# One memory for one-hots and strip ring, and the second layer's first sum begun in the fused stage

### Which function is being tuned?

```python
# layer i of the graph network; norm[e] = dinv[row[e]] * dinv[col[e]]
h = x @ W[i]
msg = h[row] * norm[:, None]
h = jax.ops.segment_sum(msg, col, num_segments=n) + b[i]
mu = jnp.mean(h, axis=-1, keepdims=True)
var = jnp.mean((h - mu) ** 2, axis=-1, keepdims=True)
h = (h - mu) * jax.lax.rsqrt(var + LN_EPS) * gamma[i] + beta[i]
x = jax.nn.relu(h)
...
def step(h, _):                       # 30 times
    h = h + 0.01 * jnp.tanh(h)
    h = h * jax.nn.sigmoid(h)
    h = _layernorm(h, ln_w, ln_b)
    h = jnp.einsum('bsc,dc->bsd', h, W) + b
    return (h, None)
```

### What does the change do?

The ring of strips is allocated before the fused stage, and the one-hots, with a few small tiles, become slices of it. Two accumulators are kept from the fused stage into the layers. SyncE loads the first two strips at the end of the fused stage, once the last one-hot product is done, and `counted_layers` no longer loads them. In slots T+1 to T+4 of the fused pipeline TensorE does 16, 28, 1 and 1 multiplications of the second layer's first sum; the remaining three are done in `counted_layers`. The skipped path gets four multiplications by zero that close the open accumulator.

```diff
@@ -604,29 +604,43 @@
             v.scalar_tensor_tensor(variance(t), tiny[:, 1:2], 1.0 / D, tiny[:, 2:3], ALU.mult, ALU.add)\
              .then_inc(stat_ch, 1)
 
+        strips = sb(h_stack, "strips", [P, RING, T * P], F16)
+        c_loaded = [sem(f"c_loaded{r}") for r in range(RING)]
+        acc = [ps(h_stack, f"acc{r}", [P, 512]) for r in range(2)]
+        PRELOADED = 2
+
+        def load_strip(sp, t, r):
+            sp.dma_start(strips[:, r, :],
+                         count_tab[bass.ds(t, 1), :, :].rearrange("a p m -> p (a m)")).then_inc(c_loaded[r], 16)
+
         FIRST = 2
 
         shares = [0] * FIRST + [T // (NG - FIRST) + (1 if j < T % (NG - FIRST) else 0) for j in range(NG - FIRST)]
         assert sum(shares) == T
         with ExitStack() as ph:
-            key_rel = sb(ph, "key_rel", [P, 2, WPT, WC], F16)
-            key_f = sb(ph, "key_f", [P, WPT, WC])
-            src_row = sb(ph, "src_row", [P, 2, WPT, WC], F16)
-            first_key = sb(ph, "first_key", [P, WPT])
-            hot_key = sb(ph, "hot_key", [P, WPT, KEYS, WC], F16)
-            hot_src = sb(ph, "hot_src", [P, 2, WPT, P, WC], F16)
+            n_key, n_src = WPT * KEYS * WC, 2 * WPT * P * WC
+            assert n_key + n_src <= RING * T * P
+            hots = strips[:, :, :].rearrange("p r m -> p (r m)")
+            hot_key = hots[:, 0:n_key].rearrange("p (j e c) -> p j e c", j=WPT, c=WC)
+            hot_src = hots[:, n_key:n_key + n_src].rearrange("p (u j e c) -> p u j e c", u=2, j=WPT, c=WC)
+            rest_f = hots[:, n_key + n_src:RING * T * P].bitcast(F32)
+            xt = rest_f[:, 0:KC * P].rearrange("p (c e) -> p c e", c=KC)
+            n_key_f = WPT * WC
+            key_f = rest_f[:, KC * P:KC * P + n_key_f].rearrange("p (j c) -> p j c", c=WC)
+            rest_h = rest_f[:, KC * P + n_key_f:].bitcast(F16)
+            key_rel = rest_h[:, 0:2 * n_key_f].rearrange("p (u j c) -> p u j c", u=2, c=WC)
+            src_row = rest_h[:, 2 * n_key_f:4 * n_key_f].rearrange("p (u j c) -> p u j c", u=2, c=WC)
+            first_key = rest_h[:, 4 * n_key_f:4 * n_key_f + 2 * WPT].bitcast(F32)
             strip = sb(ph, "strip", [P, 2, T, P], F16)
             counts = sb(ph, "counts", [P, 2, NG + 1])
             counts_sum = sb(ph, "counts_sum", [P, NG + 1])
             low = sb(ph, "f_low", [P, D])
             total = sb(ph, "f_total", [P, D])
             xr = sb(ph, "f_xr", [P, D])
-            xt = sb(ph, "f_xt", [P, KC, P])
             tiny = sb(ph, "f_tiny", [P, 4])
             part_sum = sb(ph, "part_sum", [P, 1])
             flags = sb(ph, "flags", [1, 2])
             win_ps = [ps(ph, f"win_ps{i}", [P, GW, 512]) for i in range(2)]
-            acc = [ps(ph, f"f_acc{i}", [P, 512]) for i in range(2)]
             xt_ps = ps(ph, "f_xt_ps", [P, 512])
             h_ps = ps(ph, "f_h_ps", [P, 512])
             total_ps = xt_ps[:, 0:2]
@@ -645,8 +659,14 @@
                             sp.wait_ge(keys_made, (k - 1) * 3)
                             load_edges_sp(sp, k, u)
                     pipeline(sp, T, 2, 2, stage)
+                    sp.wait_ge(win_done, T * NG)
+                    for r in range(PRELOADED):
+                        sp.wait_ge(strip_stored[r], 16)
+                        load_strip(sp, r, r)
                     sp.wait_ge(strip_stored[0], 16 * ((T + 1) // 2))
                     sp.wait_ge(strip_stored[1], 16 * (T // 2))
+                    for r in range(PRELOADED):
+                        sp.wait_ge(c_loaded[r], 16)
...
@@ -813,6 +833,15 @@
                                 for c in range(KC):
                                     last = nc.tensor.transpose(xt_ps[:, c * P:(c + 1) * P], xr[:, c * P:(c + 1) * P], ident[:, :])
                                 last.then_inc(x_turned, 1)
+                        if isinstance(k, int) and k >= T + 1:
+                            first, end = ((0, 16), (16, T - 5), (T - 5, T - 4), (T - 4, T - 3), (T - 3, T - 3))[k - T - 1]
+                            for s in range(first, end):
+                                if s == 0:
+                                    pe.wait_ge(c_loaded[0], 16)
+                                    pe.wait_ge(both, T - 1)
+                                pe.wait_ge(lo_made, T + s + 1)
+                                nc.tensor.matmul(acc[1][:, :], strips[:, 0, s * P:(s + 1) * P], h_ab[1][:, s, :],
+                                                 start=s == 0, stop=False)
                     pipeline(pe, T, 6, 2, stage)
                     pe.wait_ge(total_made, 2)
                     pe.wait_ge(xt_copied, 2 * T)
@@ -889,7 +918,6 @@
                     pipeline(act, T, 6, 2, stage)
 
 
-        strips = sb(h_stack, "strips", [P, RING, T * P], F16)
         half_strip = T * P // 2
         assert CH <= half_strip
         dst_col = strips[:, 0, :].bitcast(F32)[:, 0:CH]
...
@@ -1051,6 +1079,10 @@
                                 for i in range(2):
                                     nc.tensor.transpose(tr[i][:, 0:P], nat[:, i, :], ident[:, :]).then_inc(g_turned, 1)
                             pe.wait_ge(split_done, 1)
+
+                            for q in range(4):
+                                nc.tensor.matmul(acc_fused[1][:, q * P:(q + 1) * P], zero_h[:, :], zero_h[:, :], start=False,
+                                                 stop=q == 3)
                             nc.tensor.matmul(deg_ps[:, :], zero_h[:, :], zero_h[:, 0:T], start=True, stop=False)
                             with pe.Fori(0, CH // U) as it:
                                 for u in range(U):
@@ -1320,10 +1352,11 @@
             elif i > 0:
                 eng.wait_ge(s, i * T - (T - 1 - t) % n)
 
+        acc_fused = acc
+
         def counted_layers():
 
 
-            c_loaded = [sem(f"c_loaded{r}") for r in range(RING)]
             x_in_loaded = [sem(f"x_in_loaded{u}") for u in range(2)]
             y_ch = sem("y_ch")
             y_stat, y_rstd, yb_made = sem("y_stat"), sem("y_rstd"), sem("yb_made")
@@ -1342,7 +1375,8 @@
                 y_mv = sb(ph, "y_mv", [P, 2, 2])
                 y_tiny = sb(ph, "y_tiny", [P, 4])
                 y_rs = sb(ph, "y_rs", [P, 2])
-                acc = [ps(ph, f"acc{r}", [P, 512]) for r in range(RING)]
+                more = [ps(ph, f"acc{r}", [P, 512]) for r in range(2, RING)]
+                acc = [acc_fused[1], more[0], more[1], acc_fused[0]]
                 xt_ps = ps(ph, "xt_ps", [P, 2, 512])
                 h_ps = ps(ph, "h_ps_l", [P, 2, 512])
 
@@ -1359,11 +1393,11 @@
                             for i in range(1, L):
                                 def stage(t, r):
                                     if is_tile(t):
+                                        if i == 1 and not late(t, PRELOADED):
+                                            return
                                         if i > 1 or late(t, RING):
                                             await_slot(sp, strip_done, i, t, RING)
-                                        sp.dma_start(strips[:, r, :],
-                                                     count_tab[bass.ds(t, 1), :, :].rearrange("a p m -> p (a m)"))\
-                                          .then_inc(c_loaded[r], 16)
+                                        load_strip(sp, t, r)
                                 pipeline(sp, T, RING, RING, stage)
 
                     @block.tensor
@@ -1383,7 +1417,7 @@
 
                                 def stage(k, r):
                                     if is_tile(k):
-                                        ahead = i > 1 and isinstance(k, int) and k == 0
+                                        ahead = isinstance(k, int) and k == 0
                                         sum_up(i, k, r, T - 3 if ahead else 0, T)
                                     if i == L - 1:
                                         return
```

More of the change, by code:

```diff
@@ L966, in uncounted_layers @@
                 x_tile = sb(ph, "x_tile", [P, D])
-                tr = [ps(ph, f"tr{i}", [P, 512]) for i in range(2)]
                 deg_ps = ps(ph, "gdeg_ps", [P, T])
                 xt_ps = ps(ph, "u_xt_ps", [P, 2, 512])
+                tr = [xt_ps[:, i, :] for i in range(2)]
                 h_ps = ps(ph, "u_h_ps", [P, 2, 512])
```

### What does the profiler show before the change?

One profiled execution on the slowest core, in us unless ns is written; L12 is line 12 of the kernel. 1 busy time (PEld: TensorE's weight loads), 2 busy tenths in 40 slices (PEclk: granted clock), 3 DMA queues, 4 the chain that ended last, 5 costly groups with the idle time before them and its releaser, 6 DMA issues. The chain is left out here.

```text
span 3777.0 us, 68164 instructions
## 1 busy us (share of the span) xinstructions
PE 3634.7 (96%) x19110; PEld 2465.1 (65%) x19111; DVE 2407.1 (64%) x7268; ACT 1687.3 (45%) x3026; POOL 1671.5 (44%) x1419
## 2 busy tenths in 40 slices
PE   6499999999989999999999899999999999999999
PEld 5255555555544444444444388888888888888888
DVE  8977777777512222235555577777777777777776
ACT  3455555555401111100000066666666666666665
POOL 5333333333100000011111277777777777777776
PEclk9699999999989999999999999999999999999999
DMA  6132332232243333344545310000000000000002
GB/s 184 37 89 88 100 92 88 88 105 88 86 171 136 136 136 136 119 166 175 175 175 175 116 57 0 0 0 0 0 0 0 0 0 0 0 0 0 0 0 68
DMA packets 183002, 281.82 MB, mean 75 GB/s; under 512 B 120117, under 2 KB 163311, under 8 KB 164132
## 3 DMA queue, kind: packets, MB, share of 16 engines
q1 hardware_dynamic: 140788, 178.41, 14.6%
q10 hardware_dynamic: 27936, 98.18, 6.8%
q0 software_dynamic: 14224, 4.59, 0.8%
HBM read 184.44 MB, written 96.66 MB: 74 GB/s over the span
## 5 line engine op out<-in xcount | busy, mean ns | idle before, releaser
L1723 PE MATMUL h_ps<-w_scan,zt 128*128 128x256 f32 x5880 | 1407.6, 379 | 0.0
L1723 PEld LDWEIGHTS h_ps<-w_scan,zt 128*128 128x128 f32 x5880 | 1052.0, 190 | 108.4
L1654 DVE SCALAR_TENSOR_TENSOR state<-h_ps,zrs,b_up 128x256 f32 (+1 forms) x1421 | 623.2, 474 | 386.2 <-PE h_ps L1723 380.9
L1689 POOL TENSOR_TENSOR h<-h,state 128x1792 f32<-128x1792 f32 x210 | 837.8, 3990 | 2.6 <-ACT h L1620 2.6
L794 PE MATMUL f_acc<-h_split,strip 128*128 128x512 f16 x2401 | 593.3, 380 | 1.3 <-DVE h_split L740 1.0
L873 ACT ACTIVATE strip<-win_ps 128x588 f16<-128x588 f32 (+1 forms) x539 | 343.7, 639 | 456.9 <-PE win_ps L782 456.6
L1633 ACT ACTIVATE z<-h 128x1792 f32<-128x1792 f32 x210 | 356.7, 1699 | 416.4 <-POOL h L1689 416.4
L1379 PE MATMUL acc<-state,strips 128*128 128x512 f16 x2401 | 528.4, 380 | 13.0 <-DMA strips<-count_tab 13.0
L1379 PE MATMUL acc<-h_split,strips 128*128 128x512 f16 x2401 | 520.7, 380 | 6.5 <-DMA strips<-count_tab 5.4
L1669 DVE BATCH_NORM_STATS2 zst<-z 128x6 f32<-128x256 f32 x1470 | 498.9, 411 | 7.8 <-ACT z L1633 7.8
L1441 ACT ACTIVATE low<-acc 128x256 f32<-128x256 f32 x98 | 37.7, 384 | 999.1 <-PE acc L1379 999.1
(11 more groups left out here) (193 smaller groups left out, 2721.6 us busy)
## 6 DMA issues: line engine op xcount, KB each, us to landing
strips<-count_tab SPq DMA_DIRECT2D x98, 1568.0 KB, 6.6
count_tab<-strip ACTq DMA_DIRECT2D x49, 1568.0 KB, 5.7
ev<-key_tab SPq DMA_DIRECT2D x686, 2.0 KB, 1.7
ev<-key_tab POOLq DMA_DIRECT2D x392, 2.0 KB, 4.6
resid_tab<-yb ACTq DMA_DIRECT2D x49, 128.0 KB, 6.6
resid<-resid_tab SPq DMA_DIRECT2D x1, 6272.0 KB, 20.8
x_in<-in_x_dram ACTq DMA_DIRECT2D x48, 128.0 KB, 6.8
xs<-in_x_dram ACTq DMA_DIRECT2D x6, 896.0 KB, 17.1
```

Source lines behind the costliest of these rows:

```text
L1654: last = v.scalar_tensor_tensor(scan_h[:, bass.ds((sh % G) * TS + i, 1), :].rearrange("p a d -> p (a d)"), h_ps[j][:, a * D:(a + 1) * D], ...
L1689: nc.gpsimd.tensor_tensor(h2[:, u, :, :], h2[:, u, :, :], scan_h[:, bass.ds((k % G) * TS, TS), :], ALU.add).then_inc(h2_done, 1)
L1723: last = nc.tensor.matmul(h_ps[j][:, a * D:(a + 1) * D], zt[:, u, 4 * j + 2 * a + c, :], w_scan[:, c, :], start=c == 0, stop=c == KC - 1)
```

### How long did it take before?

| what | value |
|---|---|
| median of 3 runs | 3777.35 us |
| profiled execution: time, span | 3778.72 us, 3777.0 us |
| TensorE (PE) busy | 3634.7 us, 96% |
| VectorE (DVE) busy | 2407.1 us, 64% |
| ScalarE (ACT) busy | 1687.3 us, 45% |
| GpSimd (POOL) busy | 1671.5 us, 44% |
| second layer's sums, first and last start | 1057.6 and 1628.1 us |
| third layer's sums, first and last start | 1634.9 and 2158.6 us |

### What was predicted before the run?

TensorE was taken to bound the kernel around the change; the second strip would end at 1068.3 instead of 1081.3, 13 us less, lowered to 12.3 us. Predicted 3765.0 us, range 3761.5 to 3768.8.

### What happened to the run time?

Run time stayed within half a per cent, down by 0.38%.

The changed kernel takes 3764.1 us (median of 6 runs, 3763.32 to 3765.73) against 3777.91 us beside it: 13.8 us less, a ratio of 0.9962 (95% interval 0.9952 to 0.9973). Predicted were 3765.0 us.

A forecast was written before the change was run, and what follows sets the result against it.

The forecast's parts named there:

- The first 16 multiplications fill a gap of 3.23 us: Fused stage's tail on TensorE: the first 16 multiplications (3.5 us) fill the 3.23 us wait for VectorE, almost free.
- The next 28 push the last product back: Fused stage's tail: 28 multiplications (6.1 us) precede the last product, which starts at about 1044.7 instead of 1040.32.
- The flag comes 3.3 us later: End of the fused stage: flag at 1048.3 instead of 1044.93, part regained because TensorE no longer idles into a lower clock.
- The strips are there in time: Fused stage's tail: strips issued when the one-hots are done should be there by the time the multiplications start.
- Flag to first instruction stays at 6.4 us: Between flag and second layer: 6.4 us stay, TensorE starts near 1054.7; being ready later than SyncE lowers 13 to 12.3 us.
- 52 multiplications cost 2.2 us extra at the lower clock: Second layer's first two strips: 3 + 49 multiplications take 11.4 us at full clock plus 2.2 us for the slow clock.
- The gain stays to the end: Behind the second strip: TensorE sets the pace to the end, so the gain of 12.3 us stays.
- The rival: one-hots written at half rate: Fused stage: VectorE writes one-hots at half rate, adding 222 us, 3987 us in all; chance of a slower kernel 0.05.

### Why was the prediction right?

**The main cause.** TensorE sets the pace, and before the change it stood still around the end of the fused stage. The change gives it 46 of the first strip's 49 multiplications there, and has the first two strips in place when the layer starts. From the fused stage's third last product to the end of the second strip, TensorE needed 48.64 us before and 34.22 us after, 14.42 us less; the measured gain is 13.8 us (3777.91 to 3764.1). A second execution of the changed kernel, on another chip, needed 34.92 us. With the shared memory alone, a kernel as fast as the one before, the stretch took 50.56 us in its profiled execution, so single executions differ there by some 2 us and the parts below hold for this pair. The 14.42 us are made of

- 6.33 us for the first strip's transfer (issued at 1051.32 before, first sum at 1057.65), no longer waited for;
- 9.94 us for 46 multiplications that the layer no longer does, at 0.216 us each: 49 take 10.74 us, the last with its full 0.38 us, so (10.74 - 0.38) / 48;
- 0.86 us less at the lower clock: 98 multiplications took 23.64 us, where 97 x 0.216 + 0.38 is 21.33; now 52 take 12.85 us instead of 11.40, so 1.45 us over instead of 2.31 (in the second execution 13.48 us, so 2.08 over and only 0.23 us less);
- less 2.58 us by which the flag comes later, and less 0.12 us between the flag and the layer's first instruction (6.51 instead of 6.39).

The sum is 14.43 us. With the loads alone in the tail the kernel was 6.6 us faster than before (3773.73 against 3780.29 us), with all 46 multiplications as well 14.1 us (3765.11 against 3779.23, on another chip); with the shared memory alone it was as before (3780.12 against 3780.29). So the loads' part is shown by a run, and the multiplications add the other 7.5 us. They need the second strip for it: with all 46 multiplications in the tail but the second strip loaded only at the layer's start, the kernel was 8.6 us faster than before (3771.67 against 3780.29).

**The steps.**

- *The first 16 multiplications fill a gap of 3.23 us and cost almost nothing.* Right: the product behind them started 4.54 us after the third last one, where it had been 4.48.
- *The next 28 push the last product back, from 1040.32 to about 1044.7.* Right: 1043.70, in an execution that was 0.63 us ahead, so 11.68 us behind the third last product where the forecast makes 12.05.
- *The flag comes 3.3 us later, since a part is given back by the clock.* Right in kind, 2.58 us in size. TensorE stayed at full clock through the tail: the last product took 1.03 us instead of 2.04, and the two closing sums 0.38 and 0.36 us instead of 0.58 and 0.57; the closing sums were left out of the forecast.
- *The strips are there in time.* Right: issued from 1019.05 on, and no wait stands in front of the multiplications at 1033.10. With the second one loaded only at the layer's start, the kernel lost 6.17 us in the same stretch, and TensorE waited 4.70 us for the transfer.
- *Flag to first instruction stays at 6.4 us, and perhaps a part is lost as TensorE is ready later.* It took 6.51 us (6.58 in the second execution), so 0.1 to 0.2 us were lost and not the 0.7 us by which the forecast was lowered from 13 to 12.3 us.
- *52 multiplications cost 2.2 us extra at the lower clock.* It was 1.45 us in the profiled execution and 2.08 us in the second one, so the size was near by one and too large by the other. With the flag's smaller delay the stretch became 14.4 us shorter in the first and 13.7 us in the second, where 13 us were summed. The forecast gain of 12.3 us was thus 1.5 us short of the measured 13.8; that the time landed within 0.9 us of the forecast was in part luck, as the kernel before measured 3777.91 us beside the changed one, 0.56 us above the 3777.35 the forecast started from.
- *The gain stays to the end.* Right: from the second strip's end to the end of the span 2695.71 us before and 2695.26 us after.
- *The rival: one-hots written at half rate from slices of one memory.* It did not happen: 1283 ns per write, 1282 before. The Trainium skill, "VectorE: DVE Perf Modes", section "What auto-detection actually checks", has the 16-bit mode depend on every tensor being 16 bits wide with a step of one; the slices keep both, and this trace agrees.

**Where my later theory fell.** I held that multiplications beyond the gaps save in the layer what they cost in front of the flag, and that anything more would be chance. In the tail the first nearly holds: with 24 multiplications there instead of 46, the flag came 3.9 us earlier and the second strip ended 0.7 to 1.5 us later. But the kernel with 24 was 3.4 us slower (3768.53 against 3765.11 us), with no overlap between the runs of the two. TensorE came back to full clock later at two later starts: the recurrence took 1589.75 and 1589.77 us in the two executions with 24, and 1588.00 us in every other one. So a count of the tail alone does not say how many multiplications belong in it, and why the clock rose later is not shown.

### What carries over to other kernels?

Where the engine that sets the pace waits at a seam between stages, move into the seam work of the next stage whose data is already there, and load the next stage's first blocks, not only the first one. Work put in front of the chain that ends the stage is not free: here 24 of the 46 multiplications about fitted the gaps, and with them alone the flag came 1.35 us earlier than before the change. The other 22 put it 3.9 us back, and took 4.6 to 5.2 us off the next stage's first two strips. Sum a seam from a fixed point ahead of it to a fixed point behind it; here the wait for the transfer alone was 6.33 us of 14.42.

### What did the runs show of the hardware?

The lower clock was paid at the layer's start in every kernel profiled here, and its price is not one number, not even for one kernel. Over the multiplications' time at full clock, the start cost 2.31 us before, 1.45 and 2.08 us in two executions of the changed kernel, and 1.93 us with 24 multiplications in the tail (18.08 us for 74, where 73 x 0.216 + 0.38 is 16.15). The timeline of weight loads of the kernel after shows the step:

```profile
1053.79 0.15 PEld L1413 LDWEIGHTS acc<-state,strips 128*128 128x128 f16 x1 [0.28 <-issue]
1054.22 0.15 PEld L1413 LDWEIGHTS acc<-state,strips 128*128 128x128 f16 x1 [0.28 <-issue]
1054.64 0.15 PEld L1413 LDWEIGHTS acc<-state,strips 128*128 128x128 f16 x1 [0.28 <-issue]
```

They follow each other at 0.43 us, against 0.216 us at full clock. The Trainium skill, "TensorE: Matmul & The Clock Gate", section "Wait — 56ns, not 53.3ns?", gives 426.7 and 215.7 ns from start to start for 512 columns at the two levels, and the trace agrees.

I had not expected that kernels which differ at one restart differ at the next ones: with 24 multiplications in the tail the third layer's start and the recurrence's start were 0.98 and 1.77 us longer than with 46, although the idle times ahead of them were the same.
